# Causal attention: the mask moves from a TensorE product to a GpSimd select on the exponentials

### Which function is being tuned?

```python
x = inputs @ W_qkv + b_qkv
x = x.reshape(Bv, HEADS, Sv, -1)
q, k, v = jnp.split(x, 3, axis=-1)
scale = (2 * HIDDEN) ** (-0.5)
qk = jnp.einsum('bhse,bhte->bhst', q, k) * scale
mask = jnp.triu(jnp.full((Sv, Sv), -jnp.inf, dtype=qk.dtype), k=1)
attn = jax.nn.softmax(qk + mask, axis=-1)
sa = jnp.einsum('bhst,bhte->bhse', attn, v).reshape(Bv, Sv, -1)
return sa @ W_out + b_out
```

### Which lines change?

The mask product `identb` x `later` (0 on and below the diagonal, -1e30 above it) is gone, with the tile `later` and its setting up. The turned scores of a unit are now one product over all columns from the diagonal block on. ScalarE's exponential therefore runs over unmasked scores; after it GpSimd sets the entries of the diagonal block above the diagonal to zero in place, one select of 128 x 128 per unit (`drop_later`), ordered behind the splitting of the maxima and a store. The value products wait for these selects instead of the exponentials.

```diff
             @block.gpsimd
             def _(pool):
+                def drop_later(b, q):
+
+                    for n in range(QU):
+                        h, kt = n // TT, n % TT
+                        wait_apart(pool, k, exp_done, b * UNITS + q * QU + n + 1)
+                        block_ = pT[:, q % 2, h, kt, kt * P:(kt + 1) * P]
+                        nc.gpsimd.affine_select(out=block_, in_=block_, compare_op=ALU.is_ge, fill=0.0, base=0,
+                                                pattern=[[1, P]], channel_multiplier=-1).then_inc(masked_done, 1)
...
                 for q in range(NQUAD):
                     split_max(0, q)
+                    if q > 0:
+                        drop_later(0, q - 1)
+
                 def turn(b):
                     for q in range(NQUAD):
                         split_max(b, q)
                         store(b - 1, q)
+                        drop_later(b, q - 1)
...
                         keys = ks[:, iq % NQUAD, h, kt * P:(kt + 1) * P]
-                        diag, rest = slice(kt * P, (kt + 1) * P), slice((kt + 1) * P, S)
-                        nc.tensor.matmul(st[jj][:, diag], k["identb"][:], later[:], start=True, stop=False)
-                        last = nc.tensor.matmul(st[jj][:, diag], keys, qs[:, iq % NQUAD, h, diag],
-                                                start=False, stop=True)
-                        if kt < TT - 1:
-                            last = nc.tensor.matmul(st[jj][:, rest], keys, qs[:, iq % NQUAD, h, rest],
-                                                    start=True, stop=True)
-                        last.then_inc(st_done, 1)
+                        nc.tensor.matmul(st[jj][:, kt * P:S], keys, qs[:, iq % NQUAD, h, kt * P:S],
+                                         start=True, stop=True).then_inc(st_done, 1)
                     pq = lagging(q, 3, first)
                     if jj in PV_AT and pq is not None:
                         kt = PV_AT.index(jj)
+                        pe.wait_ge(masked_done, b * UNITS + pq * QU + QU - TT + kt + 1)
                         if kt == 0:
-                            pe.wait_ge(exp_done, b * UNITS + (pq + 1) * QU)
                             pe.wait_ge(v_in[pq % NQUAD], (b + pq // NQUAD + 1) * 16)
```

More of the change, by code:

```diff
@@ L307, in project_self @@
             "u_turned", "hi_done", "rest_done", "mid_done", "lo_done"))
-        later_0, last_out = s.sem("later_0"), s.sem("last_out")
+        last_out = s.sem("last_out")
         xr = w["x"].rearrange("b (t p) d -> b t p d", p=P)
@@ L370, in make_constants @@
                 def make_constants(pool):
-                    v, ks, later, later_done = held["v"], held["ks"], held["later"], held["later_done"]
+                    v, ks = held["v"], held["ks"]
                     nc.gpsimd.memset(v[:].rearrange("p q n e -> p (q n e)"), 1.0).then_inc(held["ones_done"], 1)
                     pool.wait_ge(held["ones_done"], 1)
[L374 to L379, removed]
+                    nc.gpsimd.memset(ks[NS * HD:].rearrange("p q h s -> p (q h s)"), 1.0).then_inc(held["k_ones"], 1)
                 def batch(b):
@@ L980, in attention_causal @@
         NC = 3
-        qs, ks, v, later = (held[n] for n in ("qs", "ks", "v", "later"))
+        qs, ks, v = (held[n] for n in ("qs", "ks", "v"))
         neg = s.sb("neg", [P, NSC, S])
@@ L997, in attention_causal @@
         (sc_done, neg_done, m_step, mparts_done, mp_done, mrow_done, m_in, st_done,
-         exp_done, pv_done, oT_done, oturned, rsum_done, o_done) = (s.sem(n) for n in (
+         exp_done, masked_done, pv_done, oT_done, oturned, rsum_done, o_done) = (s.sem(n) for n in (
             "sc_done", "neg_done", "m_step", "mparts_done", "mp_done",
-            "mrow_done", "m_in", "st_done", "exp_done", "pv_done", "oT_done", "oturned", "rsum_done", "o_done"))
+            "mrow_done", "m_in", "st_done", "exp_done", "masked_done", "pv_done", "oT_done", "oturned", "rsum_done", "o_done"))
         s.sems += held["scope"].sems
@@ L1119, in _ @@
                     turn(b)
-                for q in range(NQUAD):
+                store(B - 1, 0)
+                drop_later(B - 1, NQUAD - 1)
+                for q in range(1, NQUAD):
                     store(B - 1, q)
@@ L1152, in pe_steps @@
                             if first and i == 0:
-                                pe.wait_ge(held["later_done"], 2)
+                                pe.wait_ge(held["k_ones"], 1)
                             pe.wait_ge(m_in, (b * NQUAD + iq + 1) * (16 * NC))
@@ L2370, in decoder_layer @@
                     held = hold_stacks(nc, first, "hs", NQUAD, [P, NQUAD, QUAD * TT, 32], NPART)
-                    held["later"], held["later_done"] = held["scope"].sb("later", [P, P], BF16), held["scope"].sem("later_done")
+                    held["k_ones"] = held["scope"].sem("k_ones")
                     project_self(nc, w, k, scratch, held)
```

### Where does the old version spend its time?

One profiled execution on the slowest core, in us unless ns is written; L12 is line 12 of the kernel. 1 busy time (PEld: TensorE's weight loads), 2 busy tenths in 40 slices (PEclk: granted clock), 3 DMA queues, 4 the chain that ended last, 5 costly groups with the idle time before them and its releaser, 6 DMA issues. The chain is left out here.

```text
span 1865.2 us, 36845 instructions
## 1 busy us (share of the span) xinstructions
PE 1655.8 (89%) x9060; PEld 878.5 (47%) x9061; DVE 1320.8 (71%) x3839; ACT 977.4 (52%) x2081; POOL 651.5 (35%) x927
## 2 busy tenths in 40 slices
PE   4884899999969978999999999868599999999998
PEld 2543455555546652333333333257445455555554
DVE  3665777777726768898888888835544588888883
ACT  1233467666636555999999999624322122222221
POOL 2011022222235423324333341155277155555541
PEclk8997699999989997999999999979799999999999
DMA  3999455655456773433444343169423233333334
GB/s 124 250 278 255 84 108 102 111 101 104 74 139 221 237 224 87 106 90 87 105 105 90 85 105 82 21 195 301 135 85 107 61 54 56 56 54 56 55 49 124
DMA packets 357974, 222.28 MB, mean 119 GB/s; under 512 B 219573, under 2 KB 333502, under 8 KB 357822
## 3 DMA queue, kind: packets, MB, share of 16 engines
q1 hardware_dynamic: 328070, 153.17, 32.6%
q0 software_dynamic: 28032, 66.61, 15.7%
q10 hardware_dynamic: 1792, 1.57, 0.4%
HBM read 142.82 MB, written 80.81 MB: 120 GB/s over the span
## 5 line engine op out<-in xcount | busy, mean ns | idle before, releaser
L896 DVE CUSTOM_DVE_ANT_0 xa_neg<-xa_sc,kx_bias 128x512 f32<-128x512 f32 x512 | 335.4, 685 | 58.9 <-PE xa_sc L829 55.8
L946 ACT ACTIVATE xa_pT<-xa_st 128x512 f32<-128x512 f32 x512 | 298.2, 616 | 27.3 <-PE xa_st L852 25.3
L1213 DVE CUSTOM_DVE_ANT_0 sa_neg<-sa_sc,kf_causal 128x128 f32<-128x128 f32 (+3 forms) x512 | 232.0, 488 | 75.9 <-PE sa_sc L1135 67.6
L2162 PE MATMUL ff_hp<-xk_w,ff_xgT 128*128 x576 | 260.3, 595 | 0.0
L1248 ACT ACTIVATE sa_pT<-sa_ring 128x512 f32<-128x512 f32 (+3 forms) x512 | 201.8, 444 | 104.9 <-PE sa_ring L1174 95.8
L829 PE MATMUL xa_sc<-hx_ks,hx_qs 96*128 96x512 bf16 x512 | 203.0, 399 | 20.1 <-DVE xa_nmax L896 11.2
L937 ACT COPY xa_st<-xa_biasT 128x512 f32<-128x512 f32 x338 | 209.9, 621 | 0.0
L852 PE MATMUL xa_st<-hx_qs,hx_ks 99*128 99x512 bf16 x512 | 194.3, 383 | 10.9 <-DVE xa_st L887 6.8
L1135 PE MATMUL sa_sc<-hs_ks,hs_qs 96*128 96x128 bf16 (+3 forms) x512 | 155.8, 316 | 9.6 <-PEq L80 7.7
L2162 PEld LDWEIGHTS ff_hp<-xk_w,ff_xgT 128*128 128x128 f32 x576 | 104.4, 191 | 104.1 <-issue 104.1
L2077 POOL DMA_INDIRECT scratch_x<-ff_ysb,ff_tok x72 | 116.3, 1615 | 97.9 <-DVE ff_ysb L2336 76.6
(11 more groups left out here) (258 smaller groups left out, 2991.7 us busy)
## 6 DMA issues: line engine op xcount, KB each, us to landing
scratch_qkv<-ps_qkv SPq DMA_DIRECT2D x32, 384.0 KB, 3.2
scratch_parts<-ps_parts POOLq DMA_DIRECT2D x28, 384.0 KB, 3.9
scratch_parts<-pc_parts POOLq DMA_DIRECT2D x28, 384.0 KB, 2.7
ps_src<-scratch_qkv SPq DMA_DIRECT2D x64, 128.0 KB, 4.3
kx_mask<-in_mask_Bx1xSxS_ik_dram SPq DMA_DIRECT2D x8, 1024.0 KB, 5.5
rt_raw<-in_L_ffn_w_dram SPq DMA_DIRECT2D x16, 512.0 KB, 5.3
hx_qs<-scratch_parts SPq DMA_DIRECT2D x32, 192.0 KB, 2.9
hx_qs<-scratch_parts SPq DMA_DIRECT2D x96, 64.0 KB, 2.6
```

What stands on the lines that cost most here:

```text
L896: nc.vector.tensor_tensor_reduce(out=neg[:, place_of(jj)], in0=sc[:, place_of(jj)], in1=bias[:, t], scale=-1.0, scalar=HUGE, op0=ALU.add, ...
L946: nc.scalar.activation(pT[:, iq % 2, h, kt], bank(i), ACT.Exp).then_inc(exp_done, 1)
L1213: nc.vector.tensor_tensor_reduce(out=neg[:, j % NSC, 0:W], in0=sc[:, j % NSC, 0:W], in1=k["causal"][:, t, 0:W], scale=-1.0, scalar=HUGE, o ...
L2162: last = nc.tensor.matmul(hp[:, qq % 2, n], xgT[:, qq, c_], of_expert(k["w13"], e)[:, n, c_], start=c_ == 0, stop=c_ == DK - 1)
```

### What were the times without the change?

| | |
|---|---|
| time, median of three (lowest to highest) | 1865.82 us (1860.72 to 1867.62) |
| profiled execution, its own time | 1866.8 us |
| profiled execution, span of its records | 1865.2 us |
| TensorE busy | 1655.8 us (89%) |
| VectorE busy | 1320.8 us (71%) |
| ScalarE busy | 977.4 us (52%) |
| GpSimd busy | 651.5 us (35%) |
| causal attention, in the profiled execution | from about 190 to 533 us |

### What happened to the run time?

The kernel now needs 0.95% less time.

The changed kernel took 1845.28 us, median of nine runs (1837.99 to 1852.40), the kernel before 1861.62 us, median of nine (1857.35 to 1867.62). The ratio on record is 0.9905, with a 95% interval of 0.989 to 0.9921: 15 to 20 us less.

What follows compares the result with a forecast made beforehand. TensorE was taken to bound causal attention: at most 31 us back from a 10.19 us step, about half lost to GpSimd, leaving 32 x 0.5 = 16 us less. Forecast 1849 us, range 1833 to 1874.

Steps and rivals of the forecast that it cites:

- TensorE bounds the stage: In causal attention TensorE sets the pace: matmuls cover 38.95 of 40 us, VectorE 31.25, ScalarE 28.05, GpSimd 8.52.
- The size of what TensorE saves: One 128-column product fewer per unit, 0.06 us each by distance of starts; 512 give at most 31 us, a 9.2 us step.
- Joining the two remaining products of a unit saves next to nothing: In the turned scores on TensorE, one product instead of two saves next to nothing, as the columns stay.
- About half of the gain is lost because GpSimd becomes nearly as tight as TensorE: Sixteen selects a step at 0.36 to 0.42 us plus 3.65 us other work: GpSimd step 9.4 to 10.4, overall about 9.7.
- VectorE and the three banks that ScalarE frees hold TensorE where it has no value product: In units without a value product, VectorE (78% busy) and the three score banks hold TensorE, so only part comes back.
- The value products' wait for the selects is covered: Value products wait for GpSimd's selects but come a step after the exponentials, so the added delay was claimed to be covered.
- the predicted 16 us: Forecast saving over the causal attention stage: 32 steps, each 0.5 us shorter, at a step of about 9.7 us.

### Why was the prediction right, and where its reasons were not?

The main cause of the outcome: 128 columns a unit left TensorE's in-order list, which sets the pace of most of causal attention, and no other part of the change that was put back or taken out alone moved the time. The steady step of 16 units fell from 10.14 to 9.47 us on average, and by 0.65 us where steps of the same kind are compared. With the mask products put back and the selects kept, the kernel took 1860.35 us, the time of before, at a step of 10.13 us; with the mask products gone and the selects taken out too it took 1845.18 us, the time of the changed kernel, at 9.47 us.

- **TensorE bounds the stage: right for most of a step.** The step shortened when columns left its list and did not when VectorE's busy time was cut by 29% (9.47 us again). But the busy share that was read for it, 38.95 of 40 us, makes the engine look tighter than it is: records of matmuls overlap, and by the distances of starts its list needed about 8.7 us of a step of 10.14 then, and 7.8 of 9.47 after the change (estimates). At the end of a step ScalarE holds it, as the fifth point shows.
- **The size of what TensorE saves, put at 0.06 us a product and at most 31 us: nearly right.** 512 columns take 0.22 us from start to start in the trace (308.29 to 308.51 us in that of the changed kernel), so 128 take 0.055 us, 0.88 us a step and 28 us in all. The record of such a product is 0.22 us long, four times as much; only the distance of starts priced it rightly. The Trainium skill, "TensorE: Matmul & The Clock Gate", section "Back-to-back issue gap", gives about 81 ns for each of a stream of 128-column products with a weight load each. The trace differs: 0.06 us with a load before every product, and the measurement decides. The same section's figure for a single product without the load, about 56 ns, is the one that comes close.
- **Joining the two remaining products of a unit saves next to nothing: right.** With them apart again the kernel took 1845.84 us, at a step of 9.48 us.
- **About half of the gain is lost because GpSimd becomes nearly as tight as TensorE: wrong, and this is the step that failed.** The prediction put a select at 0.36 to 0.42 us with its gap and GpSimd's step at 9.4 to 10.4 us. It took the 0.17 us gap from operations that wait for each other and added a part of it to the duration. The selects do not wait for each other: where their exponentials are done, seven in a row follow each other at 0.24 us, less than their own record of 0.29 us. Where GpSimd waits between them, it waits for ScalarE's exponentials, because it has caught up. What GpSimd needs is about 7.5 us of a step of 9.47, and with the selects taken out nothing got faster (1845.18 us).
- **VectorE and the three banks that ScalarE frees hold TensorE where it has no value products: half right.** Of the 0.88 us a step that left the list, 0.65 came back, step for step. The missing 0.23 us lie nearly all at the end of the step, from the last value products to the turning of the output, where units have no value product as the prediction said: five mask products left that stretch, worth 0.275 us, and it shortened only from 2.64 to 2.58 us. ScalarE works there without a pause. With its exponentials over half the columns the stretch fell to 2.16 us, the step to 8.99 us and the time to 1832.91 us; VectorE's maxima over half the columns changed none of them, alone or on top of that.
- **The value products' wait for the selects is covered: right.** The profile puts 16.2 us of waiting before their weight loads down to the selects (between 240 and 480 us), but with the selects taken out the step has the same length (9.47 us). Between 285 and 465 us those loads stand idle for 19.4 us with the selects, by all causes, and for 19.6 us without.

So the predicted 16 us met the measured 16.3 us partly by chance. The loss was ascribed to an engine that had room, and set at half, where the steady steps of the trace give back three quarters (0.65 of 0.88 us, 21 us over 32 steps). That the medians differ by less, 15 to 20 us, is not explained by a run; the first and last steps, where TensorE's granted clock is below 1.00 for part of the time, vary from execution to execution. The predicted 1849 us started from a median of three runs, 1865.82 us; the median of nine is 1861.62, which is why the measured 1845.28 us lies 4 us below the forecast.

### What carries over to other kernels?

Price an operation that is added to an engine by the distance of starts in a run of independent ones; a gap seen between dependent ones is the price of a dependence. When columns leave an in-order list, count the gain by stretches of the list: it comes back where that engine was running, and not where it was waiting for another.

### What was not expected of the hardware?

- GpSimd's selects overlap: records of 0.29 us at 0.24 us from start to start in a row of seven, in a stage where VectorE is 82% busy.
- With the scores of a unit again in two products, twelve more products and weight loads a step at the same columns cost 0.01 us, although the record of each load is 98 ns long, more than the 0.055 us that 128 columns take from start to start.
- Busy share did not name the limit. Between 285 and 465 us of the changed kernel VectorE was busy 147.5 of 180 us (82%) and ScalarE 132.1 (73%), and it was ScalarE that held the step. The Trainium skill, "Perfetto Trace Analysis", section "Identifying the Most-Contended Engine", advises for these engines to go by occupancy and take the highest first (TensorE it judges by other measures). Between these two engines the runs of this stage do not agree: less work for the one with the higher share changed nothing, less for the other took 12 us.
- A wait moves to the next cause: with VectorE's busy time cut by 29%, the 0.18 us that TensorE waited for it at the end of a step became 0.21 us of waiting for ScalarE, and the step kept its length.
